# A fused convolution-attention and quantised feed-forward block: the reversed kernel stored first, and tokens rounded and turned ahead of their bias factors

**Profile.** The page is one execution under the profiler, slowest core; times in us unless marked ns, Lnnn a source line. Parts: engine busy times, 40 slices in busy tenths (PEclk is TensorE's granted clock), DMA queues, the critical chain, the costliest instruction groups (busy, mean ns, idle before and its releaser), DMA issues. The chain is left out here.

```text
span 381.3 us, 6450 instructions
## 1 busy us (share of the span) xinstructions
PE 347.2 (91%) x1650; PEld 212.7 (56%) x1650; DVE 297.5 (78%) x811; ACT 271.4 (71%) x527; POOL 206.2 (54%) x235
## 2 busy tenths in 40 slices
PE   1697888999999999999999999999999999998385
PEld 0475564657474656656564747565665656573142
DVE  4699967878778796978787877879687878787662
ACT  3696877778685858687776868595868877766461
POOL 5601814748474646657484847465665749447210
PEclk9998989999999999999999999999999999999799
DMA  6779852443517090716244261809081615031002
GB/s 184 254 250 328 238 146 84 80 114 78 146 40 182 3 217 3 181 39 142 78 97 123 58 162 27 193 0 220 0 187 34 141 52 101 11 77 34 1 0 55
DMA packets 47586, 41.56 MB, mean 109 GB/s; under 512 B 32009, under 2 KB 32009, under 8 KB 47570
## 3 DMA queue, kind: packets, MB, share of 16 engines
q1 hardware_dynamic: 47570, 41.37, 42.6%
HBM read 29.73 MB, written 4.29 MB: 89 GB/s over the span
## 5 line engine op out<-in xcount | busy, mean ns | idle before, releaser
L490 PE MATMUL ps_y<-prod,band 128*128 128x320 f32 x640 | 184.2, 442 | 1.3 <-DMA band<-kern_reversed 1.3
L490 PEld LDWEIGHTS ps_y<-prod,band 128*128 128x128 f32 x640 | 121.0, 194 | 47.7 <-issue 2.2
L933 POOL TENSOR_TENSOR prod<-c_ext 128x1024 f32<-128x1024 f32 x31 | 72.7, 2365 | 2.7 <-ACT c_ext L705 2.7
L534 PE MATMUL ps_f<-w1s,xq_t 128*128 128x512 bf16 x240 | 61.8, 380 | 4.6 <-DVE xq_t L1174 4.3
L1181 DVE TENSOR_REDUCE gmaxs<-g 128x1 f32<-128x512 f32 x60 | 41.0, 685 | 29.5 <-ACT g L792 29.5
L1077 DVE TENSOR_TENSOR z<-ps_y,q_ext 128x256 f32<-128x256 f32 x128 | 53.3, 417 | 4.2 <-PE ps_y L490 3.3
L550 PE MATMUL ps_f<-w2s,gq_t 128*128 128x512 bf16 x224 | 55.1, 379 | 0.0
L1081 DVE TENSOR_TENSOR z<-ps_y,q_ext 128x256 f32<-128x256 f32 x128 | 53.2, 416 | 0.5
L960 POOL TENSOR_TENSOR folded_head<-folded_head 128x96 f32<-128x96 f32 x31 | 12.1, 389 | 66.7 <-DVE folded_head L1100 65.4
L817 ACT ACTIVATE g<-g,rounder,to_int 128x1024 f32<-128x1024 f32 x29 | 35.8, 1234 | 14.5 <-DVE to_int L1151 14.5
L792 ACT ACTIVATE g<-ps_f,unit 128x512 f32<-128x512 f32 x60 | 41.3, 688 | 5.7 <-PE ps_f L538 5.7
(11 more groups left out here) (138 smaller groups left out, 511.1 us busy)
## 6 DMA issues: line engine op xcount, KB each, us to landing
band<-kern_reversed SPq DMA_DIRECT2D x32, 256.0 KB, 4.4
c_in<-in_ctx SPq DMA_DIRECT2D x16, 256.0 KB, 4.8
x_in<-in_x SPq DMA_DIRECT2D x16, 256.0 KB, 3.8
g<-in_L_ffn_w SPq DMA_DIRECT2D x8, 512.0 KB, 5.7
x_res<-in_x SPq DMA_DIRECT2D x16, 256.0 KB, 3.7
out<-y_out SPq DMA_DIRECT2D x16, 256.0 KB, 3.0
y_out<-in_L_ffn_w SPq DMA_DIRECT2D x4, 512.0 KB, 6.7
gq_t<-in_L_ffn_w SPq DMA_DIRECT2D x4, 512.0 KB, 6.1
```

The lines of the kernel that those rows point to most:

```text
L490: last = nc.tensor.matmul(ps_y[lb][:, 0:NPR], band[p][:, head, at:at + P], prod[p][:, mb, head, :], start=(mb == 0), stop=(mb == lb))
L534: nc.tensor.matmul(bank[:], xq_t[:, kb, :], w1s[:, kb, n * L:(n + 1) * L], start=(kb == 0), stop=False)
L933: pe_.tensor_tensor(*products_of(p, half), ALU.mult).then_inc(prod_ready[half], 1)
```

**Starting point.**

| | before |
|---|---|
| median of three runs | 380.47 us (380.38 to 381.39) |
| the profiled execution's own time | 383.06 us |
| its span | 381.3 us |
| PE busy in the span | 347.2 us (91%) |
| DVE, ACT, POOL busy | 297.5, 271.4, 206.2 us (78, 71, 54%) |
| PE busy from 0 to 14.67 us | 3.29 us, granted clock 1.00 |
| PE busy from 30 to 60 us | 11.94 of 15 us, then 11.19 of 15 us; granted clock 0.89 in both |
| PE busy from 100 to 340 us | 237.16 of 240 us |
| PE busy from 352 to 366 us | 8.24 of 14 us, granted clock 0.76 |

**Reference program.**

```python
# x, ctx: (8, 256, 512) f32; ssm_kernel (32, 512); D (32,); w1 (2048, 512); w2 (512, 2048)
def xattn(k, v, q, ssm_kernel, D, head_dim):        # k = v = ctx, q = layernorm(x)
    kv = einsum('bhil,bhjl->bijhl', k_, v_)         # 32 heads of 8 channels
    y = irfft(rfft(kv, 1024) * rfft(ssm_kernel, 1024))[..., :512]   # causal convolution
    out = einsum('bijhl,bhil->bjhl', y + kv * D, q_)
def activation_quant(x):
    scale = 127.0 / clip(max(abs(x), -1), 1e-5)
    return clip(round(x * scale), -128, 127) / scale
def bit_linear(x, w, b, dim_in):                    # simple_rms_norm: x / rms * dim ** -0.5
    return activation_quant(simple_rms_norm(x, dim_in)) @ (sign(w) * mean(abs(w))).T + b
def ffn(x): return bit_linear(gelu(bit_linear(x, w1, b1, 512)), w2, b2, 2048)
x = x + xattn(ctx, ctx, layernorm(x), ssm_kernel, D, 8)
x = x + ffn(layernorm(x))
```

**Modification.** The order of the first DMAs changes: the bias column is loaded and the reversed kernel stored before the first weight piece and tile 1's x and context, and the second weight piece is loaded after the bands. ScalarE takes the sign and the sum of weight piece 0 before it places tile 0's q, and GpSimd runs one small `pow` ahead of the one that is needed. In every tile ScalarE rounds the tokens ahead of the bias factors, VectorE makes the rounding scale ahead of the factors' scale, and TensorE transposes the tokens before it waits for the factors. In the last tile the rounded tokens have a signal of their own, so they are placed and multiplied before the factors are transposed; two of the three remaining maxima of tile 14 go ahead of the placing of tile 15's tokens on VectorE.

```diff
@@ -70,6 +70,7 @@
         ones = sb("ones", [P, P])
         rounder = sb("rounder", [P, 1])
         gelu_first = sb("gelu_first", [P, 1])
+        power_first = sb("power_first", [P, 1])
         minus_half = sb("minus_half", [P, 1])
         inner_eps = sb("inner_eps", [P, 1])
         w1s = sb("w1s", [P, LB, INNER], BF16)
@@ -176,6 +177,7 @@
         w_turned = sem("w_turned")
         w_placed = sem("w_placed")
         table_loaded = sem("table_loaded")
+        power_warm = sem("power_warm")
         w_total = sem("w_total")
         w_totalled = sem("w_totalled")
         w_mean_step = sem("w_mean_step")
@@ -225,6 +227,7 @@
         factors_ready = sem("factors_ready")
         tokens_rounded = sem("tokens_rounded")
         xq_turned = sem("xq_turned")
+        last_factors_turned = sem("last_factors_turned")
         xq_t_ready = sem("xq_t_ready")
         factors_t_ready = sem("factors_t_ready")
         first_ready = sem("first_ready")
@@ -386,15 +389,15 @@
             sp.dma_start(D_col[:], D.rearrange("(h a) -> h a", a=1)).then_inc(kern_in, 16)
             sp.dma_start(c_in[0][:], rows_of(ctx, 0)).then_inc(c_loaded[0], 16)
             sp.dma_start(x_in[0][:], rows_of(x, 0)).then_inc(x_loaded[0], 16)
-            load_x_and_c(0, 1, False)
-            load_weights(range(0, 1))
+            sp.dma_start(b1_cols[:], b1.rearrange("(p n) -> p n", p=P)).then_inc(b1_in, 16)
             sp.wait_ge(kern_step, 2)
             sp.dma_start(kern_dram[:], kern_rev[:]).then_inc(kern_stored, 16)
-            load_weights(range(1, 2))
+            load_weights(range(0, 1))
+            load_x_and_c(0, 1, False)
             sp.wait_ge(kern_stored, 16)
             load_band(0, 0, False)
+            load_weights(range(1, 2))
             load_weights(range(2, STAGES))
-            sp.dma_start(b1_cols[:], b1.rearrange("(p n) -> p n", p=P)).then_inc(b1_in, 16)
             load_weights(range(4, 6))
 
             def iteration(j, p, prepare, convolve, first, second):
@@ -506,18 +509,21 @@
 
             def transpose_tokens():
                 for kb in range(LB):
-                    nc.tensor.transpose(ps_b[:, kb * P:(kb + 1) * P], cent_ints[kb], ident_bf[:])
-                nc.tensor.transpose(ps_b[:, LB * P:(LB + 1) * P], factors[:], ident_bf[:]
-                                    ).then_inc(xq_turned, 1)
+                    last = nc.tensor.transpose(ps_b[:, kb * P:(kb + 1) * P], cent_ints[kb], ident_bf[:])
+                return last
+
+            def transpose_factors():
+                return nc.tensor.transpose(ps_b[:, LB * P:(LB + 1) * P], factors[:], ident_bf[:])
 
             def turn_tokens(j, p, others):
                 t = 2 * j + p
                 pe.wait_ge(tokens_rounded, t + 1)
-                pe.wait_ge(factors_ready, t + 1)
                 if others:
                     pe.wait_ge(xq_t_ready, t)
                     pe.wait_ge(factors_t_ready, t)
                 transpose_tokens()
+                pe.wait_ge(factors_ready, t + 1)
+                transpose_factors().then_inc(xq_turned, 1)
 
             def first_product(j, p, others, chunks=range(NCH)):
                 t = 2 * j + p
@@ -627,11 +633,14 @@
                 if first and prepare:
                     first_product(*one, second)
 
-            def first_product_last(j, chunks):
+            def first_product_last(chunks):
                 for n in chunks:
                     for kb in range(LB):
                         nc.tensor.matmul(ps_y[n][:], xq_t[:, kb, :], w1s[:, kb, n * L:(n + 1) * L],
                                          start=(kb == 0), stop=False)
+
+            def first_bias_last(chunks):
+                for n in chunks:
                     nc.tensor.matmul(ps_y[n][:], xq_t[:, LB, :], bias_rows[:, n * L:(n + 1) * L],
                                      start=False, stop=True).then_inc(first_ready, 1)
 
@@ -660,14 +669,20 @@
                 turn_attention(j, 1, False)
                 first_product(j, 0, True, range(3, NCH))
                 pe.wait_ge(tokens_rounded, t + 1)
-                pe.wait_ge(factors_ready, t + 1)
                 pe.wait_ge(xq_t_ready, t)
                 pe.wait_ge(factors_t_ready, t)
-                transpose_tokens()
+                transpose_tokens().then_inc(xq_turned, 1)
                 pe.wait_ge(z_ready, 2 * LB * (t + 1))
                 pe.wait_ge(xq_t_ready, t + 1)
+                first_product_last(range(0, 1))
+                pe.wait_ge(factors_ready, t + 1)
+                transpose_factors().then_inc(last_factors_turned, 1)
+                first_product_last(range(1, 2))
                 pe.wait_ge(factors_t_ready, t + 1)
-                first_product_last(j, range(NCH))
+                first_bias_last(range(0, 2))
+                for n in range(2, NCH):
+                    first_product_last(range(n, n + 1))
+                    first_bias_last(range(n, n + 1))
                 turn_g_last(j, 0)
                 for p in range(2):
                     t = 2 * j + p
@@ -764,9 +779,12 @@
                 nc.scalar.activation(cent[:], cent[:], ACT.Identity, bias=rounder[:], scale=to_int1[p][:]
                                      ).then_inc(tokens_rounded, 1)
 
-            def place_factors(j, p, others):
-                t = 2 * j + p
-                act.wait_ge(xq_turned, t + 1)
+            def place_factors(j, p, others, last=False):
+                t = 2 * j + p
+                if last:
+                    act.wait_ge(last_factors_turned, 1)
+                else:
+                    act.wait_ge(xq_turned, t + 1)
                 act.wait_ge(xq_t_ready, t + 1)
                 if others:
                     act.wait_ge(first_ready, NCH * t)
@@ -827,11 +845,6 @@
                     act.wait_ge(w_turned, 2 * W_PAIRS)
                 at = slice(half * INNER // 2, (half + 1) * INNER // 2)
                 nc.scalar.activation(gq[:, at], g_halves[:, at], ACT.Copy, bias=-OFFSET).then_inc(gq_ready, 1)
-
-            place_c(0, 0)
-            square_c(0, 0, False)
-            make_q(0, 0)
-            place_q(0, 0, False)
 
             def sign_weights(pairs):
                 for k in pairs:
@@ -846,11 +859,15 @@
                         nc.scalar.activation(w_dump[:], w_stage[k % STAGES], ACT.Abs,
                                              accum_out=abs_sums[:, m, n:n + 1]).then_inc(w_summed[0], 1)
 
+            place_c(0, 0)
+            square_c(0, 0, False)
+            make_q(0, 0)
+            sign_weights(range(0, 1))
+            place_q(0, 0, False)
+
             def iteration(j, p, prepare, convolve, first, second):
                 now, one, two_, nxt = (before(j, p, n)[:2] for n in (0, 1, 2, -1))
                 start = 2 * j + p if isinstance(j, int) else 99
-                if start == 0:
-                    sign_weights(range(0, 1))
                 if prepare:
                     place_c(*nxt)
                     square_c(*nxt, first)
@@ -874,8 +891,8 @@
                 if start == 0:
                     sign_weights(range(7, 10))
                 if first:
+                    round_tokens(*one)
                     bias_factors(*one, second)
-                    round_tokens(*one)
                     place_factors(*one, second)
                 if second:
                     scale_output(*two_, start > 3)
@@ -894,9 +911,9 @@
 
             def drain(j):
                 gelu_and_squares(j, 0, True)
+                round_tokens(j, 1)
                 bias_factors(j, 1, True)
-                round_tokens(j, 1)
-                place_factors(j, 1, True)
+                place_factors(j, 1, True, last=True)
 
                 act.wait_ge(folded_ready, 2 * TILES - 1)
                 act.wait_ge(last_fold_step, 2)
@@ -1002,6 +1019,9 @@
             pe_.memset(kern_rev[:, L:BAND], 0.0).then_inc(pads_set, 1)
             pe_.memset(bias_rows[:], 0.0).then_inc(pads_set, 1)
             pe_.memset(factors[:], 0.0).then_inc(pads_set, 1)
+
+            pool.wait_ge(pads_set, 5)
+            pe_.tensor_tensor(power_first[:], ones[:, 0:1], minus_half[:], ALU.pow).then_inc(power_warm, 1)
             make_rstd1(0, 0)
 
             multiply_c(0, 0, 1)
@@ -1161,9 +1181,9 @@
                 t = 2 * j + p
                 invert_largest(t, scale1_step)
                 dve.wait_ge(scale1_step, 2 * t + 2)
+                make_to_int(to_int1[p], norm1[p], to_int1_ready)
                 v.tensor_scalar(per_unit1[p][:, 0:1], biggest[:, 1:2], 127.0, w_mean_inv[:, 0:1],
                                 ALU.mult, ALU.mult).then_inc(per_unit1_ready, 1)
-                make_to_int(to_int1[p], norm1[p], to_int1_ready)
                 make_unit(unit1[p], w_mean[:, 0:1], unit1_ready)
 
             def place_tokens(j, p, others):
@@ -1417,8 +1437,9 @@
                 largest_centred(j, 1)
                 largest_of_tokens(j, 1)
                 scale_tokens(j, 1)
+                largest_g(j, 0, range(1, 3))
```

(2 more changed lines are left out.)

**Predicted.** TensorE, busy in 237 of 240 us from 100 to 340 us, was taken as the bound, so only the ends could shorten: 380.5 - 1.2 (start) - 2.2 (drain) = 377.1 us, 8 times in 10 between 375.0 and 379.2.

**Effect.** Run time went down by 0.79%.

| | before | changed |
|---|---|---|
| median of five runs each | 380.69 us (380.38 to 382.05) | 378.20 us (377.98 to 378.61) |
| ratio, 95% interval | | 0.9921 (0.9896 to 0.9945) |
| the profiled execution's own time, its span | 383.06 us, 381.3 us | 378.15 us, 376.4 us |
| PE busy from 100 to 340 us | 237.16 of 240 us | 236.67 of 240 us |

The change takes about 2.5 us off. The spans differ by 4.9 us because the profiled execution before was also 2.4 us over its kernel's median: its sixteenth weight piece came late (ScalarE waited 1.35 us for it at 47.66 us), and in no other trace of this study were the weights' means ready as late as there (53.10 us; 49.3 to 51.2 elsewhere). So the two traces are not subtracted from end to end here; stretches are compared by their own first and last events.

The account below looks back on a forecast made before the run.

Parts of the forecast that it names:

- The drain's mechanism: Last tiles: tokens rounded ahead of factors, two maxima in VectorE's gap; tile 14's half rounded about 2.4 us earlier, 2.2 us gained.
- tile 15's first chunk: In the drain: claimed to be multiplied by the time ScalarE has rounded tile 14's half; no size of its own.
- In every other tile the new order: From 100 to 340 us, TensorE busy in 237 of 240 us: new order of rounding and factors brings next to nothing.
- The start: Kernel's beginning: bands and third weight piece earlier, weight piece 0 taken before tile 0's q; 1.2 us gained.
- The band wait of 1.28 us: First convolution's wait for its band, at most 1.28 us to gain; 0.8 us left after q's later placing.
- the extra pow: Warm pow before tile 0's q; even with it, q is placed about half a microsecond later.
- The earlier arrival of piece 2: Third weight piece, for which ScalarE waited 1.75 us at 18.11, is issued earlier; counted within the start's 1.2 us.
- The way to the slower side: Weight piece 0 lands after 11 us, delaying q, TensorE and weights; clock drops, half the drain's gain lost: 381.8 us.

**Why the prediction was right, and where a term of it was wrong.**

**The cause of the gain is the drain.** The change as a whole took the median from 380.69 to 378.20 us. With only the new orders of every tile and of the last one the kernel took 378.88 us against 380.61 (ratio 0.9945, with an interval of 0.9919 to 0.9972); with only the new start 380.55 against 380.61 (1.000, 0.9976 to 1.0024). From the last tile's residual to the last output the traces show 24.66 us before and 22.13 after.

**The drain's mechanism held.** The prediction said that the tokens' rounding, no longer behind 1.3 us of factors, and two maxima in VectorE's gap would let ScalarE round tile 14's half about 2.4 us earlier, and that all behind it would follow, for 2.2 us. Measured from the residual, that rounding came 2.53 us earlier, and the last output 2.53 us too. With the maxima alone put back the drain was 1.18 us longer than the changed kernel's, with the factors alone put back in the last tile 1.18 us as well. (These are lengths in one trace each; the two kernels' medians, 379.54 and 380.30 us, point the same way but scatter by more.) The two are terms of one chain: tokens rounded, turned, placed, then what is left of the maxima, then tile 14's scale.

**TensorE was close behind as the next limit.** The prediction took tile 15's first chunk to be multiplied by the time ScalarE has rounded tile 14's half. In the changed kernel's trace it was: the bias products of the first two chunks began at 358.83 us, and ScalarE's rounding ends at 359.70. In three other traces with the new drain it was not quite, and ScalarE took up that chunk 1.27, 1.44 and 1.73 us after it had begun the rounding instead of 1.15. TensorE's granted clock goes with it: it was 0.50 (the level of 1.2 GHz) up to 357.89 us in the changed kernel's trace, 4.0 us after the tokens' rounding had begun, and in the trace with weight pieces 4 to 15 loaded by half up to 359.69 us, 7.0 us after. There 0.70 us of the gain was given back and the drain took 22.83 us.

**In every other tile the new order brought next to nothing, as forecast.** TensorE was busy in 237.24 of the 240 us from 100 to 340 us with only the new start, and in 237.28 with only the new orders of the tiles and the drain. No run had the new order in the tiles without that in the drain.

**The start was the mis-sized term: 1.2 us forecast, nothing measured.** By the interval of the run with the new start alone, up to 0.9 us could hide in the scatter, but not 1.2. Weight pieces are counted from 0 here. Three steps of the term failed.

1. The band wait of 1.28 us at the first convolution was read from one execution. With the old start and only the drain changed it was 0.44 us and the convolution began at 13.97 us; with the new start it began between 13.82 and 13.98 us in all traces. The new start removes the wait, but placing q later (12.05 us instead of 11.28) takes it back: there is no head start to speak of at TensorE.
2. The prediction let the extra pow shorten the way to q. It takes 0.61 us by itself and changes nothing for the next one, which still takes 1.52 us (1.55 before). In all ten traces that one begins some 0.1 us after VectorE's product of two operands in SBUF, the on-chip memory (1.2 us), and ends about 0.4 us behind that product; at about 11.8 us, with no such product running, the same operation takes 0.55 us. So a wait for VectorE explains it and a first use does not. The Trainium skill, SBUF — State Buffer, "SBUF: two separate sides", says that VectorE and GpSimd have one pair of ports in common, and that a VectorE operation with two inputs in SBUF and a GpSimd operation that reads SBUF exclude each other to the end of the one that started first. The trace agrees; no run moved the product away to prove it.
3. The earlier arrival of piece 2, the third, was counted as a gain of the whole start. ScalarE did take it earlier, by 1.5 us against the trace before and by 0.9 against that with only the drain changed, but VectorE did not follow. In the changed kernel VectorE reached a cast of 128x16 elements at 18.46 us, and it took 1.37 us instead of 0.17, to 19.83, while GpSimd's products ran until 19.79. In the eight traces with the cast in this place it ended between 19.73 and 19.87 us wherever it had begun, and the sum of piece 3, which VectorE owes before piece 7 may load, started at 22.3 to 22.5 us. With the cast moved behind it, the sum started at 21.68 us and the cast took 0.16 us, which shows the stall. (The Trainium skill's section named above says the same of VectorE operations in a mode with two ports; the trace agrees, but no run shows that the cast runs in such a mode.) Yet with the cast moved the time was 378.19 us, the same as without. Piece 9 goes into the buffer of piece 5, and VectorE began the sum of piece 5 at 25.53 us in the changed kernel and at 25.70 with the cast moved, so that piece 9 was issued at 26.98 us instead of 26.82 and its sign came at 32.72 instead of 31.98. Its transfer is a limit of its own: with pieces 4 to 15 loaded by half, which leaves the right weights out, piece 9 was issued at 26.7 to 26.8 us with either start and its sign came at 29.9, but the time of the kernel before fell by only 0.6 us.

**The margin.** The sum gave 377.1 us, a fall of 3.4; measured were 378.2 and a fall of 2.5, within the forecast range of 375.0 to 379.2. The range was wide enough for a start that brought nothing, and the drain's 2.53 us for 2.2 covered a little of it. The way to the slower side, piece 0 landing late, did not happen: ScalarE took its sign at 10.07 us, straight behind q's scaling, and the price was only the 0.77 us by which q was placed later. The 381.8 us named for that way are at least 0.4 us more than its priced terms give (one or two microseconds added at the start, half of 2.2 gained in the drain); the drop of the clock, which it also names, has no price.

**What stays open.** The load of piece 9 took 5.7 us from issue to sign with the cast moved and 5.2 without, and no run left out the loads beside it (bands, x and context of tile 2). Nor is it known why 2.1 us won at piece 9 with halved pieces become 0.6 us of time. Single executions of these kernels also scatter by 1 to 2 us and more, part of it in waits for one late DMA.

**What to carry to other kernels.**

In a drain, where one chain alone sets the end, look for what an engine does between two links of it: put work that only the far end needs (here the factors) behind the link, and work that waits in the queue behind it (here the maxima) into the engine's gap; both are read directly from the idle times in the trace. At a start that feeds many engines, a wait removed is worth only its distance to the next limit: compare the time of one event well downstream (here the sum of the fourth weight piece and the sign of the tenth) before and after, and do not add up waits of one execution. Before moving work out of the way of a stalled engine, follow the queue to the event that counts: work moved behind the fourth piece's sum still stood ahead of the sixth's, which releases the tenth.

**What the runs showed of the hardware that was not expected.**

A VectorE cast of 128x16 elements takes 0.17 us alone and up to 1.37 us beside a long GpSimd product, ending within 0.1 us of that product's end; a GpSimd pow of 128x1 takes 0.55 us with only a VectorE memset beside it and 1.5 to 1.6 us begun beside a VectorE product of 1.2 us. Neither is told as a wait by the profile: both stand there as busy time.
